# All normalised rows written ahead into the scatter rows, item words written one scatter earlier, and shared chunk 0 begun in the drain of the attention loop

### What is the reference?

```python
# x: (32, 125, 24) -> h: (32, 121, 128), E = 16 experts, 2 shared, top 4, F = 512
def reference(x, ...):
    h = _L0_tok_ref(x, ...)                       # 5-frame window, relu, batch norm
    h = h + _L0_attn_ref(_layernorm(h), ...)      # 8 heads of 16
    h = h + _L0_ffn_ref(_layernorm(h), ...)
    return h

def _L0_ffn_ref(x, ...):
    gate_probs = softmax(x @ gate_w.T)
    top_v, top_i = top_k(gate_probs, 4)
    top_v = softmax(top_v)
    combine = einsum('tk,tke->te', top_v, one_hot(top_i, E))
    for e in range(E):      # routed
        routed += combine[:, e:e+1] * (gelu(x @ re_w1[e] + re_b1[e]) @ re_w2[e] + re_b2[e])
    for j in range(2):      # shared
        shared += gelu(x @ se_w1[j] + se_b1[j]) @ se_w2[j] + se_b2[j]
    return routed + shared / 2
```

### What was edited?

- The normalised sequence no longer goes into a buffer `xln` of four sequences but into the row place `x2_rows[:, b]`, which the second normalisation later overwrites. GpSimd therefore no longer waits for TensorE between sequences: it does all 32 normalisations and bias additions one after the other, and the scatters all come behind them. The second normalisation on VectorE has a wait for the transpose that reads the first. Before, 18 of the scatters stood between the last six sequences, three behind each.
- The item words of the next four sequences are written between the third and the fourth scatter of the present four, except at the start of a group of eight sequences.
- The first six first-layer matmuls of shared chunk 0 are issued in the last slots of TensorE's loop (four at slot 40, one each at slots 42 and 43), and the first five of their activations in the last five slots of ScalarE's loop. The rank matmuls of the last group come before the eighth of these matmuls and no longer before the seventh.
- The groups of the gating stay at eight sequences.

```diff
--- before.py
+++ after.py
@@ -57,13 +57,14 @@
     R = 8
     PRE = 8
     GS = 8
+    HALF = 4
     CAP = N + TS
     NULL_AT = E * CAP
     SPARE = 16
     WU = F + FB
     FIRST_G = 8
-    EARLY = 26
     IN_LOOP = 3
+    AHEAD = 6
     LOW = S // 16 * 16
     MAGIC = 12582912.0
     BN_EPS = LN_EPS = 1e-5
@@ -105,7 +106,6 @@
         rstd1 = sb("rstd1", [S, B])
         rstd2 = sb("rstd2", [S, B])
         eps_col = sb("eps_col", [S, 1])
-        xln = sb("xln", [S, 4, C])
         xlnt = sb("xlnt", [P, 2, S])
 
         w_flat = sb("w_flat", [P, 34 * S])
@@ -398,7 +398,7 @@
             sp.wait_ge(null_in, 16)
             sp.wait_ge(tails_in, 16 * E)
             for h in range(2):
-                sp.wait_ge(sorted_in[h], 16 * 4 * K * (B // GS))
+                sp.wait_ge(sorted_in[h], 16 * K * (B // 2))
             sp.wait_ge(tiles_ok, 1)
             sp.wait_ge(comb_ok, K - 1)
 
@@ -450,27 +450,25 @@
             pool.wait_ge(rstd1_ok, 1)
 
             def normalise(b):
-                after(pool, x_t_psum, b - 3)
-                nc.gpsimd.tensor_scalar(xln[:, b % 4, :], y_all[:, b, :], mean1[:, b:b + 1], rstd1[:, b:b + 1],
+                nc.gpsimd.tensor_scalar(x2_rows[:, b, 0:C], y_all[:, b, :], mean1[:, b:b + 1], rstd1[:, b:b + 1],
                                         ALU.subtract, ALU.mult).then_inc(x_ln, 1)
 
             def add_bias(b):
                 pool.wait_ge(x_ln, b + 1)
                 nc.gpsimd.tensor_tensor(y_all[:, b, :], y_all[:, b, :], bo_all[:, :], ALU.add).then_inc(bias_added, 1)
 
-            def write_ids(g, k, half):
+            def write_ids(n):
+                g, k, half = n // (2 * K), n // 2 % K, n % 2
+                if k == 0:
+                    pool.wait_ge(slots_ok, (2 * HALF * g + HALF * half) // GS + 1)
                 if k > 0:
-                    pool.wait_ge(sorted_in[half], 16 * 4 * (g * K + k))
-                seqs = slice(GS * g + 4 * half, GS * g + 4 * half + 4)
+                    pool.wait_ge(sorted_in[half], 16 * HALF * (g * K + k))
+                seqs = slice(2 * HALF * g + HALF * half, 2 * HALF * g + HALF * half + HALF)
                 nc.gpsimd.tensor_copy(row_ids[:, seqs, C], ids_u[:, k, seqs]).then_inc(ids_set, 1)
 
-            def scatter(g, k, u):
-                half, b = u // 4, GS * g + u
-                if u == 0 and k == 0:
-                    pool.wait_ge(slots_ok, g + 1)
-                if u % 4 == 0:
-                    write_ids(g, k, half)
-                    pool.wait_ge(ids_set, 2 * (g * K + k) + half + 1)
+            def scatter(n, u):
+                g, k, half = n // (2 * K), n // 2 % K, n % 2
+                b = 2 * HALF * g + HALF * half + u
                 pool.indirect_dma_start(ordered, bass.IndirectOffsetOnAxis(ap=slot_u[:, k, b:b + 1], axis=0),
                                         x2_rows[:, b, :], None).then_inc(sorted_in[half], 16)
 
@@ -478,14 +476,18 @@
             for b in range(B):
                 normalise(b)
                 add_bias(b)
-                for n in range(3 * (b - EARLY), 3 * (b - EARLY) + 3):
-                    if n >= 0:
-                        scatter(n // (GS * K), n // GS % K, n % GS)
-            for n in range(3 * (B - EARLY), K * B):
-                scatter(n // (GS * K), n // GS % K, n % GS)
+            groups = K * (B // HALF)
+            for n in range(groups):
+                if n % (2 * K) == 0:
+                    write_ids(n)
+                pool.wait_ge(ids_set, n + 1)
+                for u in range(HALF):
+                    scatter(n, u)
+                    if u == HALF - 2 and (n + 1) % (2 * K) != 0:
+                        write_ids(n + 1)
 
             for h in range(2):
-                pool.wait_ge(sorted_in[h], 16 * 4 * K * (B // GS))
+                pool.wait_ge(sorted_in[h], 16 * K * (B // 2))
             nc.gpsimd.memset(b2_sb[:, :, :], 0.0).then_inc(b2_zero, 1)
 
             def save(t):
@@ -574,6 +576,12 @@
                 for s, name, n in ((x2t_sb, "y", y), (q_t_sb, "t", t), (o_sb, "n", n), (p_t_sb[1], "b", b)):
                     if name in last or not 14 <= i < B+5:
                         after(pe, s, n)
+
+            def up(c, e, fb, banks=FB):
+
+                after(pe, f1_sb, c * (SH * FB) + (e * FB + fb - banks + 1), 10 ** 6)
+                nc.tensor.matmul(ps[:, fb % banks, 0:CW], w1_sb[:, e, fb * P:(fb + 1) * P],
+                                 xt_all[:, bass.ts(c, CB), :], start=True, stop=True).then_inc(f1_psum, 1)
 
             def slot(i):
 
@@ -651,7 +659,7 @@
                     b = i - 4
                     pe.wait_ge(x_ln, b + 1)
                     ma_free(i, "k", k=i - 4, x=i - 4)
-                    nc.tensor.transpose(ps[:, MA, 0:S], xln[:, b % 4, :], ident_s).then_inc(x_t_psum, 1)
+                    nc.tensor.transpose(ps[:, MA, 0:S], x2_rows[:, b, 0:C], ident_s).then_inc(x_t_psum, 1)
                 if lives(i - 8):
                     b = i - 8
                     pe.wait_ge(o_sb, b + 1)
@@ -683,14 +691,16 @@
                                               v_pad[:, b % 4, 0 + n, :], prob_t[:, b % 2, 0, n, :],
                                               start=True, stop=True)
 
+                if i == B + 8:
+                    pe.wait_ge(w_in, W_ALL)
+                    pe.wait_ge(s_exp[0], B)
+                    pe.wait_ge(s_exp[1], B)
+                    for n in range(FB):
+                        up(0, 0, n)
+                if B + 9 < i <= B + 9 + AHEAD - FB:
+                    up(0, 1, i - B - 10)
+
             slots(slot, -4, -13)
-
-
-            def up(c, e, fb, banks=FB):
-
-                after(pe, f1_sb, c * (SH * FB) + (e * FB + fb - banks + 1), 10 ** 6)
-                nc.tensor.matmul(ps[:, fb % banks, 0:CW], w1_sb[:, e, fb * P:(fb + 1) * P],
-                                 xt_all[:, bass.ts(c, CB), :], start=True, stop=True).then_inc(f1_psum, 1)
 
             def down(c):
                 bank = 4 + c % 2
@@ -711,10 +721,9 @@
                 nc.tensor.matmul(ps[0:S, 7, 0:E], every, before_now[:, B // GS, :], start=True,
                                  stop=True).then_inc(totals_psum, 1)
 
-            pe.wait_ge(w_in, W_ALL)
             for c in range(PRE):
-                for n in range(SH * FB):
-                    if c == 0 and n == 6:
+                for n in range(AHEAD if c == 0 else 0, SH * FB):
+                    if c == 0 and n == SH * FB - 1:
                         for g in range(IN_LOOP, B // GS):
                             ranks(g, 6)
                         totals()
@@ -821,6 +830,11 @@
             nc.scalar.copy(bo_all[:, :], ps[0:S, MD, 0:C]).then_inc(bo_sb, 1)
             nc.scalar.copy(bq_all[:, :], ps[0:S, MD, C:2 * C]).then_inc(bo_sb, 1)
             act.wait_ge(pads_zero, PADS)
+
+            def gelu(c, e, fb, banks=FB):
+                act.wait_ge(f1_psum, c * (SH * FB) + (e * FB + fb + 1))
+                nc.scalar.activation(act_t[:, e, fb, :], ps[:, fb % banks, 0:CW], ACT.Gelu,
+                                     bias=column("b1", e * FB + fb)).then_inc(f1_sb, 1)
 
             def slot(i):
 
@@ -889,13 +903,10 @@
                     after(act, pr_psum, b - 1)
                     nc.scalar.copy(o_t[:, b % 2, :], ps[:, PT0, 0:S]).then_inc(o_t_sb, 1)
 
+                if i >= B + 8 and i - B - 8 < AHEAD - 1:
+                    gelu(0, (i - B - 8) // FB, (i - B - 8) % FB)
+
             slots(slot, -4, -13)
-
-            def gelu(c, e, fb, banks=FB):
-                act.wait_ge(f1_psum, c * (SH * FB) + (e * FB + fb + 1))
-                nc.scalar.activation(act_t[:, e, fb, :], ps[:, fb % banks, 0:CW], ACT.Gelu,
-                                     bias=column("b1", e * FB + fb)).then_inc(f1_sb, 1)
-
 
             def gates():
                 act.wait_ge(g_diff, 1)
@@ -906,7 +917,7 @@
 
             for c in range(PRE):
                 after(act, f2_psum, c, 10 ** 6)
-                for n in range(SH * FB):
+                for n in range(AHEAD - 1 if c == 0 else 0, SH * FB):
                     gelu(c, n // FB, n % FB)
                 if c == 2:
                     gates()
@@ -1088,6 +1099,7 @@
                 if lives(i - 10):
                     b = i - 10
                     dve.wait_ge(rstd2_ok, b // CB + 1)
+                    dve.wait_ge(x_t_psum, b + 1)
                     v.tensor_scalar(x2_rows[:, b, 0:C], y_all[:, b, :], mean2[:, b:b + 1], rstd2[:, b:b + 1],
                                     ALU.subtract, ALU.mult).then_inc(x2_sb, 1)
                 if lives(i - 3):
```

### Where does the old version spend its time?

How to read it: one execution, slowest core, us unless ns; L and a number is a source line. 1 busy time by engine, 2 the same in 40 slices (tenths; PEclk the granted TensorE clock), 3 DMA queues, 4 the chain that set the end, 5 groups by cost and what they waited for, 6 DMA issues and landing times.

```text
span 702.5 us, 17646 instructions
## 1 busy us (share of the span) xinstructions
PE 630.0 (90%) x4770; PEld 506.9 (72%) x4771; DVE 336.3 (48%) x1159; ACT 387.5 (55%) x1240; POOL 341.1 (49%) x404
## 2 busy tenths in 40 slices
PE   4679999999986999999449999999999999999497
PEld 1457777777764767776449999999999999899232
DVE  1637787888985574100014444444444444444143
ACT  2738888888873346334015555555555555555354
POOL 1042222215877787777724444444444444444354
PEclk9759999999996899999859999999999999999699
DMA  8980000000111231111113222222222222210597
GB/s 184 330 246 2 3 2 2 3 1 23 35 45 48 55 84 45 41 47 46 47 48 92 63 62 62 64 63 64 60 64 61 63 61 63 63 56 31 144 245 193
DMA packets 53721, 51.15 MB, mean 73 GB/s; under 512 B 11136, under 2 KB 43233, under 8 KB 53617
## 3 DMA queue, kind: packets, MB, share of 16 engines
q1 hardware_dynamic: 42874, 33.26, 19.0%
q0 software_dynamic: 10496, 16.95, 8.1%
q10 hardware_dynamic: 279, 0.07, 0.1%
HBM read 31.34 MB, written 21.00 MB: 75 GB/s over the span
## 4 chain that ended last, share of the span: by engine, by line
PE 60%; POOL 22%; issue 8%; DMA 5%; SPq 3%; DVE 1%; ACT 1%; DVEq 0%; ACTq 0%
PE ps L752 21%; POOL ordered L474 19%; PE ps L741 18%; DMA w_all<-results 3%; PE ps L732 2%; PE ps L647 2%; SPq L425 2%; PE ps L631 2%; PE ps L604 2%; DMA w_flat<-xT 2%; PE ps L666 1%; PE ps L612 1%; PE ps L673 1%; PE ps L585 1%; PE ps L593 1%
## 5 line engine op out<-in xcount | busy, mean ns | idle before, releaser
L920 ACT ACTIVATE hg_t<-ps,w_flat 128x128 f32<-128x128 f32 x544 | 155.6, 369 | 161.8 <-PE ps L741 161.8
L493 POOL DMA_INDIRECT results<-pad_v,xg x136 | 135.3, 995 | 163.2 <-DVE pad_v L1254 160.4
L752 PE MATMUL ps<-w_all,hg_t 128*128 x1088 | 154.8, 285 | 7.5 <-issue 4.9
L474 POOL DMA_INDIRECT ordered<-store,slot_u x128 | 137.2, 1072 | 39.7 <-issue 30.0
L752 PEld LDWEIGHTS ps<-w_all,hg_t 128*128 128x128 f32 x1088 | 132.4, 192 | 24.0 <-issue 20.8
L741 PE MATMUL ps<-w_flat 128*128 128x128 f32 x1088 | 145.9, 278 | 0.0
L741 PEld LDWEIGHTS ps<-w_flat 128*128 128x128 f32 x1088 | 133.9, 194 | 0.4
L1236 DVE COPY w_flat<-w_all 128x516 f32 x136 | 59.8, 440 | 72.9 <-issue 72.9
L1254 DVE COPY pad_v<-ps 128x128 f32<-128x128 f32 x136 | 39.7, 292 | 93.9 <-PE ps L752 93.9
L454 POOL TENSOR_SCALAR xln<-y_all,mean,rstd 121x128 f32<-121x128 f32 x32 | 25.5, 795 | 111.5 <-PE ps L654 75.1
L896 ACT ACTIVATE act_t<-ps,cols_sb 128x484 f32<-128x484 f32 x64 | 42.0, 665 | 55.9 <-PE ps L692 49.3
(11 more groups left out here) (179 smaller groups left out, 805.5 us busy)
## 6 DMA issues: line engine op xcount, KB each, us to landing
xg<-ordered SPq DMA_DIRECT2D x136, 64.5 KB
w_all<-results SPq DMA_DIRECT2D x8, 896.0 KB
w_all<-re_w SPq DMA_DIRECT2D x4, 1024.0 KB, 8.3
w_all<-re_w SPq DMA_DIRECT2D x16, 256.0 KB, 7.1
results<-pad_v,xg POOLq DMA_INDIRECT x136
ordered<-store,slot_u POOLq DMA_INDIRECT x128
y<-y_all SPq DMA_DIRECT2D x8, 224.0 KB
w_flat<-xT SPq DMA_DIRECT2D x6, 187.5 KB
```

The source lines that it names most:

```text
L474: pool.indirect_dma_start(ordered, bass.IndirectOffsetOnAxis(ap=slot_u[:, k, b:b + 1], axis=0), x2_rows[:, b, :], None).then_inc(sorted_in ...
L493: pool.indirect_dma_start(results, bass.IndirectOffsetOnAxis(ap=xg_ids[:, t % U, C:C + 1], axis=0), yg[:, t % R, :], None).then_inc(yg_out ...
L752: mm = nc.tensor.matmul(ps[:, 4 + r % 2, 0:C], hg_t[:, r % 4, fb, :], w_all[:, e, at:at + C], start=(fb == 0), stop=(fb == FB - 1))
L920: g = nc.scalar.activation(hg_t[:, q % 4, fb, :], ps[:, 2 + q % 2, fb * TS:(fb + 1) * TS], ACT.Gelu, bias=w_t[:, q % 4, F + fb:F + fb + 1])
```

### How long did it take before?

| what | before |
|---|---|
| time, median of 3 runs | 705.35 us (704.49 to 707.22) |
| the profiled execution's own time | 704.31 us |
| its span | 702.5 us |
| mean granted TensorE clock, share of full speed | 0.943 |
| busy PE / DVE / ACT / POOL | 630.0 / 336.3 / 387.5 / 341.1 us |
| chain that ended last, by line | POOL scatters (L474) 19%, PE routed down (L752) 21%, PE routed up (L741) 18% |
| the 128 scatters | 137.2 us busy, mean 1072 ns, first at 165.28 us, last at 354.38 us |
| GpSimd normalisations (L454) | 32, mean 795 ns |

### Did it help?

Run time went down by 1.6%.

| | before | changed |
|---|---|---|
| time, median | 705.57 us (704.49 to 707.22, 4 runs) | 694.38 us (693.17 to 695.1, 4 runs) |
| ratio, 95% interval | | 0.9843 [0.9822, 0.9865] |
| the profiled execution: time, span | 704.31, 702.5 us | 694.53, 692.7 us |
| mean granted TensorE clock | 0.943 | 0.940 |
| scatters: first start, last start, from first to last | 165.28, 354.38, 189.10 us | 165.81, 343.65, 177.84 us |

The kernel became faster by 11.2 us (1.6%). A second comparison, told among the experiments, gave 8.8 us.

The account below looks back on a forecast made before the run. GpSimd's chain of 128 scatters, from 165 to 355 us, was taken to end last between attention loop and routed experts. The sum was 705.35 - 6.4 (pairs) - 0.8 (item words) = about 698.1 us, range 694.5 to 701.5 us.

Parts of the forecast that it names:

- Five pairs of a normalisation and a bias addition out of the row of scatters: Between GpSimd's scatters: each pair delays the next scatter by 1.28 us, so removing five saves 6.4 us.
- The row would be fed in time: First group's 32 scatters end near 209 us, just behind the second group's slots at 207.9; later groups' slots by 240.
- The feared slower loop: Loop ahead of the scatters: 32 pairs beside VectorE might make the first scatter 8 us later, time about 706 us.
- Earlier item words: Among the scatters: removes a wait of at most 0.1 us, 31 times; 0 to 3 us, taken as 0.8.
- Early chunk 0: TensorE in the drain: beginning chunk 0 there gains nothing, only lengthens the 18.25 us idle before the first routed tile.

Follow-up runs that it names:

- A second comparison: The changed kernel run once more, on the chip of the run with eight extra matmuls, against the kernel before: 695.1 us, ratio 0.9868.
- the kernel with the filled idle time: Changed kernel without early chunk 0, with eight more first-layer matmuls on TensorE after the last shared chunk, into an unread bank: 693.82 us, ratio 0.9847.

### Why was the forecast right in its direction and too small?

The forecast was 698.1 us from 705.35 us, 7.2 us less, with 694.5 us as its lower bound; the changed kernel took 694.38 us, 11.2 us less, just below that bound. The main cause of the measured outcome is GpSimd's row of 128 scatters, which was the chain that ended last between the attention loop and the routed experts and got shorter by 11.3 us from its first to its last scatter (189.1 to 177.8 us). In these two profiles 9.6 us of that reached the first routed result (367.5 to 357.9 us): the row started 0.5 us later, and the way from the last scatter to the first result was 1.2 us longer. Two parts of the change made the row shorter, and experiments put a number on each: with the rows written ahead alone the kernel took 698.12 us beside 704.18 us (6.1 us), and with the earlier item words added 695.0 us (3.1 us more). Beginning shared chunk 0 early in the kernel before, and nothing else, left it at 704.05 us; what it does once the row is short is not resolved.

- **Five pairs of a normalisation and a bias addition out of the row of scatters, forecast 6.4 us: right.** By the distances between scatters they are 6.5 us, by time 6.1 us. Reading what one inserted pair delays the next scatter by (1.28 us), not its busy time, was enough.
- **The row would be fed in time: right, with nothing to spare.** The forecast had the first 32 scatters end at 209 us and the slot numbers of the second group of eight sequences there at 207.9 us. In the first profile of the changed kernel the scatters ended at 209.18 us and VectorE had the slots at 209.22 us; the next copy started 0.1 us after the scatters. In the second profile it was 209.88 and 208.61 us. A still shorter row would wait for VectorE here. The slots of the third group (239.6 us) and of the fourth (247.7 us, forecast 240) came long before they were needed.
- **The feared slower loop, with GpSimd doing 32 pairs without a pause: did not come.** The first scatter started at 165.81 us instead of 165.28.
- **Earlier item words, forecast 0.8 us: this is the term that was mis-sized.** The item word is the number in each scattered row that GpSimd rewrites, with a copy of 0.2 us, every four scatters; the change writes it one scatter earlier. The forecast had put the gain as "a wait of at most a tenth of a microsecond, 31 times", which is 3.1 us, and then took 0.8 because the copy stays in the queue. But the copy's 0.2 us and the wait behind it are separate: the copy stayed, and the scatter behind it started 0.18 us after it instead of 0.30. The distance across a copy fell from 1.52 to 1.40 us, at 28 places (the copies at the start of a group are not written early): 3.4 us. With the copies put back at the start of their four scatters, and nothing else, it was 1.52 us again and the kernel took 698.16 us; the kernels with the rows ahead, without and with the early words, differ by 3.1 us. With 3.4 in place of 0.8 the sum is 705.35 - 6.4 - 3.4 = 695.5 us. Every copy that the next scatter needed had 0.30 to 0.32 us behind it and every early one 0.18 to 0.19 us, in all eight profiles; the early copy also has another place among the four scatters, and no run parted the place from the wait.
- **Early chunk 0 "gains nothing: it only lengthens that idle time": half right.** It gained nothing measurable, but the idle time of TensorE ahead of the routed experts, 18.25 us before, became shorter. Four first-layer matmuls of the chunk now stand ahead of the last four transposes of the attention loop, in a stretch at half clock: they held TensorE from 224.65 to 231.0 us, where the kernel before had idled from 220.2 to 222.7. The matmuls that rank the items of the third group for the gating came at 236.2 instead of 227.8 us, the gating of the fourth group behind them, and TensorE waited 5.7 us for it with its early matmuls already done. So the shared chunks end later: 345.6 us with the early chunk alone and 341.5 without; 10.3 us later in the changed kernel's first profile, where the clock besides had fallen at 204 us already, before the early chunk began and some 12 us sooner than in the kernel before. In the second profile it fell at about 214 us and the chunks ended at 348.8 us. The 18 us of slack took all of this.
- **What was not thought of: the slack is used up from both sides.** Scatters 10.7 us earlier and TensorE up to 10.3 us later left nothing. In the first profile TensorE came last: its first routed up matmuls began at 352.8 us, while GpSimd's scatters would have allowed about 343.65 + 6.7 = 350.3 us (6.7 us is that distance in the kernel before, where the scatters were last). In exchange TensorE came without idle time and at the full clock. In the second profile the scatters were last again, with 2 us of idle time on TensorE. In the kernel without the early chunk, with 8.8 us of idle time, eight routed matmuls took 1.91 us instead of 1.06 to 1.07, and the first result came 13.1 us after the last scatter instead of 11.7 to 12.3.
- **Somewhat over a microsecond stays open.** The two parts give 9.8 us by the sum and 9.2 us by experiment; the two comparisons of the changed kernel gave 11.2 and 8.8 us, and their intervals overlap between 0.984 and 0.9865, which holds the 0.986 of the sum. In the first profile the scatters beyond their usual distances cost 7.4 us, in all the other profiles 8.3 to 9.0 us. The spread of executions is thus enough for the rest; that nothing else is in it is not shown.

### What carries over to other kernels?

Where a queue of like instructions bounds a stage, measure distances from start to start, by what stands between two of them, and multiply by the count: a scatter that waited for the copy just in front of it cost 0.12 us more here each time, 3.4 us in the row, and writing the copy one scatter earlier removed that. Count the places that the code really changes: 28 here, not 31. Work for another engine that is moved forward into a drain is not free even with 18 us of slack: it stood in the queue ahead of what others waited for, ended the shared chunks 4 us later by itself, and in one profile made TensorE the last by some 2.5 us once the row of scatters had got shorter. When the slack between two chains goes to zero, the next shortening of the one is bounded by the other; look at the clock of the engine that used to idle, too.

### What did the runs show of the hardware?

In each profile two scatters take 2.0 to 3.3 us instead of the usual 1.01, and both lie over a VectorE operation with two operands in SBUF. In the kernel before, GpSimd and VectorE, timelines of the same stretch:

```profile
249.27 3.02 POOL L474 DMA_INDIRECT ordered<-store,slot_u  x1 [0.30 <-issue]
252.29 0.20 POOL L465 COPY store<-ids_u 121x4 uint32<-121x4 uint32 x1
252.79 1.03 POOL L474 DMA_INDIRECT ordered<-store,slot_u  x1 [0.30 <-POOL store L465]
254.12 3.04 POOL L474 DMA_INDIRECT ordered<-store,slot_u  x1 [0.30 <-issue]
```

```profile
248.98 2.42 DVE L1190 TENSOR_TENSOR w_flat<-tile_end,wide_sb 1x2176 f32<-1x2176 f32 x1
251.43 2.41 DVE L1192 TENSOR_REDUCE tile_e<-w_flat 1x136 f32<-1x2176 f32 x1
253.87 2.41 DVE L1193 TENSOR_TENSOR w_flat<-w_flat,tile_step 1x2176 f32<-1x2176 f32 x1
```

Both long scatters lie over a TENSOR_TENSOR, which reads two operands in SBUF, and end 0.9 us after it; the reduction of the same length between them, with one input, left its scatters at 1.03 us. In the changed kernel the two operations came at 259.28 and 264.18 us, and the scatters over them took 2.02 and 3.21 us and again ended 0.9 us after them. So it is in all eight profiles: the two operations start between 247.9 and 264.2 us, at other times in each, and all 16 times the scatter over their end takes 2.0 to 3.3 us and ends 0.89 to 0.91 us after them, while the two reductions of the same length stretch none. This agrees with the Trainium skill, SBUF — State Buffer, section "SBUF: two separate sides", which says that VectorE and GpSimd share a pair of ports and that the one that comes second waits for the whole instruction of the other, and counts VectorE operations with two SBUF inputs among those that take it, against a GpSimd operation that reads SBUF. The two cost some 4 us in the row of scatters of the kernel before (3.02 + 3.04 us beside 1.01 us each). No experiment here took them away, so that is read from the overlaps, not tested.

TensorE's clock had only its two levels, 1.2 and 2.4 GHz (0.50 and 1.00 in the stretches that hold no step), in every profile, which is what the Trainium skill, TensorE: Matmul & The Clock Gate, section "What's actually happening", states. Where it steps down is not the same from one execution to the next: in the thinning end of the attention loop it fell at about 204 us in one profile of the changed kernel and at about 214 us in the other. And it can dip after having been full: in the kernel with the filled idle time TensorE stood still for 2.06 us before 349.1 us and then began the routed experts, and the clock was 1.00 up to 351.8 us, 0.50 from there to 355.2 us and 1.00 again behind. In the second profile of the changed kernel, with 2.03 us of idle time before 350.8 us, it stayed at 1.00.
